# Feed-forward loop of a token mixer: the read of the transposed part moved ahead of the mean square in ScalarE's order

## The chip, the cores and the metric

The kernel runs on one core of a Trainium2 chip. The metric is the time of one execution on the device, in microseconds, as a median over runs. All arithmetic spoken of here is fp32.

## What is computed

An image is made into tokens by four spectral layers (Fourier transform, products of low modes, inverse transform, batch norm, GELU), text tokens are appended, a linear attention block with its residual follows, and last a block of 30 feed-forward steps with a residual. The change lies in these 30 steps only:

```python
def step(h, _):
    h = h + 0.01 * jnp.tanh(h)
    h = h * jax.nn.sigmoid(h)
    h = _layernorm(h, ln_w, ln_b)
    h = jnp.einsum('bsc,dc->bsd', h, W) + b
    return (h, None)
x, _ = jax.lax.scan(step, x, None, length=N_ITERS)
```

There are 32 x 192 = 6144 tokens of 64 channels. They lie in SBUF as 128 partitions x 48 tokens x 64 channels.

## The kernel before

The program is written by hand, engine by engine, with semaphores. First comes the tokenizer with its DRAM scratch, then the attention stage, both in SBUF tiles of their own, and then the feed-forward loop (`tokens_normed` holds its state h). The loop moves no data to or from DRAM.

The 48 tokens of a partition are cut in four parts (PARTS = 4) of 12 tokens, so that every wide instruction is 128 x 768. The count m runs over 30 x 4 = 120 parts, k = m % 4 names the part. The four parts do not depend on each other; part k of the next step needs part k of this one, four counts later. Each engine has a function `slot(m, k)` that issues its share for several parts at different stages, in an order that is fixed by the code, and each of its instructions waits on semaphores:

- ScalarE: `tanh(m)` (L1264, into PSUM, after the bias add of part m - 4 and after the nudge of m - 1 has freed the place), `gate(m)` (L1268, SiLU, after the nudge of m), `read_turned(m - 1)` (L1272, copies the transposed part from PSUM to SBUF, after the transposes of m - 1), `square(m - 1)` (L1276, after that read), `mean_square(m - 2)` (L1281, 12 columns: squares the means that the product left in PSUM, after the square sums of m - 2).
- VectorE: `nudge(m)` (L1425, h + 0.01 tanh h, after the tanh), `rescale(m - 2)`: ten small steps of 12 columns (L1444 to L1453, the inverse square root of the variance, the first after the mean square) and a wide one that scales the product's result (L1456).
- TensorE: `product(m - 1)` (L1185, 24 matmuls by the centered weights, after the read of m - 1 and the rescale of m - 3), `turn(m)` (L1177, 6 transposes, after the gate of m and the read of m - 1), `square_sums(m - 1)` (L1194, 24 small matmuls, after the square of m - 1). The product and the square sums of odd and even parts use different PSUM banks; the transposed part has one place in PSUM.
- GpSimd: the bias add (L1058), after each wide step of VectorE.

Ahead of the loop over 29 steps stand four slots, and behind it one or two, that leave out what doesn't exist yet or any more.

Of the kernel before, what the change touches and what calls it, by code (L numbers as in the profile page):

```python
# [883 lines left out]
def build_mixer(nc, t, hcat, out):  # L884
# [14 lines left out]
    with ExitStack() as ctx:  # L899
# [103 lines left out]
        PARTS = 4  # L1003
# [3 lines left out]
        def grp(x, g):  # L1007
            return x[:, g * 8:g * 8 + 8, :]
# [4 lines left out]
        def pairs(x, g):  # L1013
            return x[:, g * 4:g * 4 + 4, :].rearrange("p i t -> p (i t)")

        @block.sync
        def _(eng):
            tokens = hcat.rearrange("b s c -> (b s) c").rearrange("(t p) c -> p t c", p=128)
            for g in range(NG):
                eng.dma_start(grp(HT, g), tokens[:, g * 8:g * 8 + 8, :]).then_inc(s_ht[g], 16)  # L1020
            eng.wait_ge(s_z, 6)
            for g in range(2):
                a = slice(64 * g, 64 * g + 64)
                for dst, src in ((WQ[a, a], "Wq"), (WKV[a, a], "Wk"), (WKV[a, 128 + 64 * g:192 + 64 * g], "Wv"),
                                 (WMB[a, a], "Wm"), (WF[a, a], "ffn_wt"), (LNW[a, :], "ln_w")):
                    eng.dma_start(dst, t[src]).then_inc(s_in, 16)  # L1026
                eng.dma_start(W1X[a, g, :], t["W1"][0:64, :]).then_inc(s_in, 16)
                eng.dma_start(W1M[a, g, :], t["W1"][64:128, :]).then_inc(s_in, 16)
            for i, n in enumerate(("g1", "b1", "g2", "b2", "ffn_b")):
                eng.dma_start(GB[:, i, :], t[n].broadcast_to((128, C))).then_inc(s_in, 16)  # L1030
            for dst, src in ((W2[:, :], t["W2"]), (ID[:, :], t["ident"]), (MASK[:, :, :], t["heads"]), (HALF[:, :], t["halves"]), (CEN[:, :], t["center"]),
                             (MC[:, :], t["meancol"])):
                eng.dma_start(dst, src).then_inc(s_in, 16)
            eng.dma_start(LNB[:, :], t["ln_b"]).then_inc(s_in, 16)
            eng.wait_ge(s_fin, NG)
            eng.dma_start(out.rearrange("b s c -> (b s) c").rearrange("(t p) c -> p t c", p=128), HT[:, :, :]).then_inc(s_out, 16)
            eng.wait_ge(s_out, 16)
# [176 lines left out]
        @block.scalar  # L1214
        def _(act):
            def squares(n):
                for g in range(NG):
                    act.wait_ge(s_ln[n], g + 1)
                    act.activation(grp(E, g), grp(D, g), ACT.Square).then_inc(s_sq[n], 1)

            squares(0)
            act.wait_ge(s_in, 16 * NIN)
            for g in range(NG):
                act.wait_ge(s_xt, g + 1)
                act.activation(pairs(XNT, g), PS[6 + g % 2][:, :], ACT.Copy).then_inc(s_xte, 1)
            for u in range(2 * NG):
                act.wait_ge(s_kv, u + 1)
                kv = PS[u % 6][:, :].rearrange("p (i k g c) -> p k i g c", i=2, k=2, g=2)
                act.wait_ge(s_z, 7)
                act.activation(VE[:, u * 4:u * 4 + 4, 0:C].rearrange("p (i g) c -> p i g c", g=2), kv[:, 1], ACT.Copy,  # L1230
                               scale=1.0 / L).then_inc(s_ve, 1)
                act.wait_ge(s_kvm, u + 1)
                act.activation(E[:, u * 4:u * 4 + 4, :], E[:, u * 4:u * 4 + 4, :], ACT.Exp).then_inc(s_kx, 1)
            act.wait_ge(s_ve, 12)
            for i in range(2):
                act.activation(VH[:, i, :, :], VE[:, :, :].rearrange("p (m a) c -> p m a c", a=3)[:, :, 1, :], ACT.Copy,
                               scale=HALF[:, i:i + 1]).then_inc(s_ve, 1)
            for g in range(NG):
                act.wait_ge(s_qm, g + 1)
                act.activation(grp(D, g), grp(D, g), ACT.Exp).then_inc(s_qx, 1)  # L1240
            for g in range(NG):
                act.wait_ge(s_mt, g + 1)
                act.activation(pairs(MT, g), PS[6 + g % 2][:, :], ACT.Copy).then_inc(s_mte, 1)
            squares(1)
            for g in range(NG):
                act.wait_ge(s_pt, g + 1)
                act.wait_ge(s_p, NG)
                act.activation(pairs(MT, g), PS[6 + g % 2][:, :], ACT.Copy).then_inc(s_pte, 1)
            for u in range(2 * NG):
                act.wait_ge(s_h, u + 1)  # L1250
                act.activation(HIDT[:, u % 2, (u // 2) * 4:(u // 2) * 4 + 4, :].rearrange("p i t -> p (i t)"),
                               PS[6 + u % 2][:, :], ACT.Relu).then_inc(s_he, 1)
            squares(2)
            squares(3)

            def part(x, k):
                return x[:, k * PT:(k + 1) * PT, :]

            act.preload_act_table_set("silu_and_others")

            def tanh(m, k):
                act.wait_ge(s_r, m + 1)
                act.wait_ge(s_hp, m + HP_CREDIT)
                act.activation(TH, part(XN, k), ACT.Tanh).then_inc(s_th, 1)  # L1264

            def gate(m, k):
                act.wait_ge(s_hp, m + HP_CREDIT + 1)
                act.activation(part(MS, k), part(D, k), ACT.Silu).then_inc(s_s, 1)  # L1268

            def read_turned(m, k):  # L1270
                act.wait_ge(s_ft, m + 1)
                act.activation(MT[:, k * 6:k * 6 + 6, :].rearrange("p i t -> p (i t)"), FT, ACT.Copy).then_inc(s_ftr, 1)  # L1272

            def square(m, k):
                act.wait_ge(s_ftr, m + FTR_CREDIT + 1)
                act.activation(part(E, k).rearrange("p t c -> p (t c)"), MT[:, k * 6:k * 6 + 6, :].rearrange("p i t -> p (i t)"),  # L1276
                               ACT.Square).then_inc(s_s2, 1)

            def mean_square(m, k):
                act.wait_ge(s_ss, m + 1)  # L1280
                act.activation(ST[:, 4, k * PT:(k + 1) * PT].rearrange("p (b j) -> p b j", b=2), FY[k % 2][:, :, :, 64],  # L1281
                               ACT.Square, scale=float(C) ** 0.5).then_inc(s_ms, 1)

            def slot(m, k, one=True, two=True, this=True):
                if this:
                    tanh(m, k)
                if two:
                    mean_square(m - 2, (k - 2) % PARTS)
                if one:
                    read_turned(m - 1, (k - 1) % PARTS)  # L1290
                if this:
                    gate(m, k)
                if one:
                    square(m - 1, (k - 1) % PARTS)

            for k in range(PARTS):
                slot(k, k, one=k > 0, two=k > 1)
            with act.Fori(1, ITERS) as n:
                for k in range(PARTS):
                    slot(PARTS * n + k, k)  # L1300
            slot(PARTS * ITERS, 0, this=False)
            slot(PARTS * ITERS + 1, 1, one=False, this=False)

# [282 lines left out]
```

## Time and profile before

| what | value |
|---|---|
| median of 3 runs | 2994.94 us (2994.13 to 2998.03) |
| the profiled execution's own time | 2994.15 us |
| its span, first to last instruction | 2992.20 us |
| granted TensorE clock, mean of the span | 0.879 |
| TensorE matmul busy | 2150.8 us (72%) |
| VectorE busy | 1887.3 us (63%) |
| ScalarE busy | 1744.7 us (58%) |
| GpSimd busy | 238.4 us (8%) |

These shares are means over the tokenizer (to about 2230 us of the span), the attention stage (to about 2473) and the feed-forward loop (2473 to 2979). For this change the loop's own rows are of use, and they stand in their own section.

### The profile page before, as it was taken

What the parts mean: (1) busy time and instruction counts of PE and PEld (TensorE: products, weight loads), DVE (VectorE), ACT (ScalarE), POOL (GpSimd) and SP (SyncE); (2) the same over time, 40 slices, a digit from 0 to 9 for tenths busy, and PEclk for the clock granted to TensorE, in tenths of its full rate; (3) what the DMA queues carried; (4) which work ended last, traced back from release to release, by engine and by line L of the source; (5) the groups of instructions that cost most, each with busy time, mean ns of one, the idle gap of its engine ahead of it and who ended that gap; (6) DMA issues with size and microseconds to landing.
All of it is one profiled execution on the core that took longest, in us unless ns stands there. A gap on an engine that the chain in (4) does not pass through costs nothing. (4 is left out here: it accounts for less than half of the span.)

```text
span 2992.2 us, 83210 instructions
## 1 busy us (share of the span) xinstructions
PE 2150.8 (72%) x32398; PEld 1359.8 (45%) x32424; DVE 1887.3 (63%) x3327; ACT 1744.7 (58%) x1972; POOL 238.4 (8%) x168
## 2 busy tenths in 40 slices
PE   2556789847878847879847778978874636777775
PEld 0333644425734425645425554432223425666665
DVE  4455467688556768657669747750006767888887
ACT  2333534356656757657666656759983116777775
POOL 0000000000000000000000000000000003444443
PEclk9778989978989978989979889989997669999999
DMA  5444569877558977458887468874431000000000
GB/s 182 156 151 159 226 234 311 302 242 256 210 194 294 317 251 259 173 219 295 296 279 259 144 239 301 310 252 155 153 113 31 1 0 1 0 0 0 0 0 21
DMA packets 198103, 522.78 MB, mean 175 GB/s; under 512 B 43293, under 2 KB 46493, under 8 KB 189725
## 3 DMA queue, kind: packets, MB, share of 16 engines
q1 hardware_dynamic: 187660, 485.74, 47.5%
q10 hardware_dynamic: 9216, 33.56, 2.9%
q8 instruction: 110, 1.80, 0.2%
q0 software_dynamic: 1072, 1.32, 0.1%
q14 instruction: 45, 0.36, 0.0%
HBM read 348.28 MB, written 173.28 MB: 174 GB/s over the span
## 5 line engine op out<-in xcount | busy, mean ns | idle before, releaser
L586 ACT ACTIVATE y_in<-y_in,bn_scale_shift 128x1024 f32<-128x1024 f32 x448 | 548.4, 1235 | 133.1 <-DMA y_in<-y_scratch 121.9
L628 ACT ACTIVATE row_modes<-ps,layer_params 128x1024 f32<-128x1024 f32 x256 | 285.0, 1113 | 376.0 <-PE ps L482 365.0
L751 DVE STREAM_TRANSPOSE arena<-y_in 128x1024 f32<-128x1024 f32 x256 | 306.0, 1223 | 199.9 <-ACT y_in L578 140.5
L390 PE MATMUL ps<-arena,c_w_forward 32*32 32x512 f32 x4096 | 206.5, 826 | 255.0 <-DVE mode_weights L758 131.0
L482 PEld LDWEIGHTS ps<-c_w_inverse,arena 64*128 64x128 f32 x4096 | 271.3, 202 | 229.7 <-issue 229.7
L476 PE MATMUL ps<-y_in,pointwise_w 64*64 64x512 f32 x2048 | 300.9, 656 | 82.3 <-DVE arena L793 73.6
L482 PE MATMUL ps<-c_w_inverse,arena 64*128 64x128 f32 x4096 | 322.4, 301 | 0.0
L799 DVE BATCH_NORM_STATS2 bn_stats<-row_modes 128x512 f32 (+1 forms) x256 | 172.4, 674 | 235.2 <-ACT row_modes L628 235.2
L793 DVE STREAM_TRANSPOSE arena<-ps 128x512 f32<-128x512 f32 x256 | 248.6, 1043 | 92.9 <-PE ps L461 90.8
L1185 PE MATMUL pm<-w_ffn_centered,message_t 128*64 128x130 f32 x2880 | 187.4, 280 | 117.7 <-ACT message_t L1272 117.7
L1058 POOL TENSOR_TENSOR tokens_normed<-tokens_normed,ffn_bias 128x768 f32<-128x768 f32 x120 | 216.8, 1806 | 516.5 <-DVE tokens_normed L1456 516.5
L390 PEld LDWEIGHTS ps<-arena,c_w_forward 32*32 32x32 f32 x4096 | 63.1, 120 | 338.6 <-issue 333.4
L1185 PEld LDWEIGHTS pm<-w_ffn_centered,message_t 128*64 128x64 f32 x2880 | 157.9, 137 | 128.4 <-ACT message_t L1272 128.4
L189 POOL DMA_DIRECT2D token_scratch<-arena x32 | 17.2, 537 | 2219.3 <-DVE arena L881 2215.9
L461 PE MATMUL ps<-arena,c_h_inverse 64*64 64x512 f32 x1024 | 151.9, 663 | 46.5 <-DVE arena L793 43.1
L593 ACT ACTIVATE modes<-ps 128x512 f32 (+1 forms) x128 | 127.0, 1097 | 99.5 <-PE ps L405 90.9
L800 DVE BATCH_NORM_STATS2 bn_stats<-row_modes 128x512 f32 (+1 forms) x256 | 172.8, 675 | 0.0
L435 PE MATMUL ps<-arena,mode_weights 128*64 128x64 f32 x4096 | 136.6, 228 | 40.5 <-DVE arena L774 16.9
L578 ACT ACTIVATE y_in<-ps,fc_b 128x1024 f32<-128x1024 f32 x64 | 71.3, 1113 | 154.0 <-PE ps L372 154.0
L435 PEld LDWEIGHTS ps<-arena,mode_weights 128*64 128x64 f32 x4096 | 130.6, 143 | 46.5 <-issue 23.6
L476 PEld LDWEIGHTS ps<-y_in,pointwise_w 64*64 64x64 f32 x2048 | 69.0, 140 | 181.0 <-issue 179.8
L551 PE MATMUL ps<-y_in,fc_w 64*128 64x512 f32 x512 | 130.8, 627 | 27.7 <-ACT arena L702 22.7
(167 smaller groups left out, 3368.3 us busy)
## 6 DMA issues: line engine op xcount, KB each, us to landing
y_in<-y_scratch SPq DMA_DIRECT2D x512, 512.0 KB, 5.1
mode_weights<-in_modew SPq DMA_DIRECT2D x64, 1024.0 KB, 7.3
y_scratch<-row_modes SPq DMA_DIRECT2D x256, 256.0 KB, 4.3
y_scratch<-row_modes SPq DMA_DIRECT2D x512, 128.0 KB, 4.5
y_scratch<-y_in ACTq DMA_DIRECT2D x64, 512.0 KB, 3.6
mode_weights<-x_parts SPq DMA_DIRECT2D x96, 72.0 KB
x_parts<-modes SPq DMA_DIRECT2D x12, 192.0 KB, 2.6
modes<-in_x SPq DMA_DIRECT2D x4, 384.0 KB, 6.4
```

The costliest lines, as they stand in the source:

```text
L390: last = pe.matmul(ps1[cb][32 * j:32 * j + 32, :], C1[row, wh, :], xts[i][row, j * 32:j * 32 + 32, wh, n * 16:n * 16 + 16], start=(wh == 0 ...
L435: last = pe.matmul(PS[i * 2 + u][kyh * 64:kyh * 64 + 64, at:at + 64], WM[:, 1 - i, m * 64:m * 64 + 64], XC[i][:, m, :, :].rearrange("p f b ...
L476: pe.matmul(psY[k % 2][64 * s:64 * s + 64, hh * 512:hh * 512 + 512], PW[64 * bp:64 * bp + 64, 64 * s:64 * s + 64], YC[64 * bp:64 * bp + 64 ...
L482: last = pe.matmul(psY[k % 2][:, at:at + 128], s4s[i][64 * hh:64 * hh + 64, k * 4 + r, :], C4[64 * hh:64 * hh + 64, :], start=False, stop= ...
L586: act.activation(YC[:, k % 4, :], YC[:, k % 4, :], ACT.Gelu, bias=SS[:, 1:2], scale=SS[:, 0:1]).then_inc(s_hc, 1)
L628: act.activation(YO[k % 4], psY[k % 2][:, :], ACT.Identity, bias=PRM[:, 2:3]).then_inc(s_ye, 1)
L751: dve.transpose(XT[i][:, k * CH:k * CH + CH], YC[:, k % 4, :]).then_inc(s_xt, 1)
L793: dve.transpose(S4[i].rearrange("p (r m) -> p m r", r=32)[:, m:m + 16, :], psS[g % 2].rearrange("p (m zk) -> p m zk", zk=32)).then_inc(s_s ...
L799: dve.bn_stats(BN[:, ds(q * 16 + k * 2, 1), :].rearrange("p a s -> p (a s)"), YO[k % 4][:, 0:512])
L800: dve.bn_stats(BN[:, ds(q * 16 + k * 2 + 1, 1), :].rearrange("p a s -> p (a s)"), YO[k % 4][:, 512:1024]).then_inc(s_bn, 1)
L1058: eng.tensor_tensor(x, x, bias, ALU.add).then_inc(s_r, 1)
L1185: pe.matmul(PM[half * 64:half * 64 + 64, FYA[k % 2][i]:FYA[k % 2][i] + 130], MT[:, k * 6 + i, half * 64:half * 64 + 64], RW[:, :, :].rearr ...
```

## The change

In ScalarE's slot the call of `read_turned` stands ahead of the call of `mean_square`. Both keep their waits, their operands and the parts they work on. The other engines' code is untouched.

```diff
             def slot(m, k, one=True, two=True, this=True):
                 if this:
                     tanh(m, k)
+                if one:
+                    read_turned(m - 1, (k - 1) % PARTS)
                 if two:
                     mean_square(m - 2, (k - 2) % PARTS)
-                if one:
-                    read_turned(m - 1, (k - 1) % PARTS)
                 if this:
                     gate(m, k)
                 if one:
```

ScalarE, one slot inside the loop before the change (`pm` is the PSUM tile, `message_t` the transposed part in SBUF, `row_stats` the small statistics):

```order
L1264 ACTIVATE pm<-tokens_normed 128x768
L1281 ACTIVATE row_stats<-pm 128x12
L1272 ACTIVATE message_t<-pm 128x768
L1267 REGISTER_ALU
L1268 ACTIVATE message<-centered 128x768
L1276 ACTIVATE work<-message_t 128x768
```

The same slot of the changed kernel:

```order
L1264 ACTIVATE pm<-tokens_normed 128x768
L1272 ACTIVATE message_t<-pm 128x768
L1281 ACTIVATE row_stats<-pm 128x12
L1267 REGISTER_ALU
L1268 ACTIVATE message<-centered 128x768
L1276 ACTIVATE work<-message_t 128x768
```

The mean square now stands between the read and the gate; the distance of the gate, the square and the tanh from each other is as before.

ScalarE, the end of the loop and the last two slots behind it, as one piece of the difference:

```order
 L1298 REGISTER_ALU
 L1298 COMPARE_AND_BRANCH
-L1281 ACTIVATE row_stats<-pm 128x12
-L1272 ACTIVATE message_t<-pm 128x768
+L1272 ACTIVATE message_t<-pm 128x768
+L1281 ACTIVATE row_stats<-pm 128x12
 L1276 ACTIVATE work<-message_t 128x768
 L1281 ACTIVATE row_stats<-pm 128x12
```

The read of the last part (m = 119) moves ahead of the mean square of the part before; the last mean square stays where it is.

## Rows read from the trace of the kernel before

**Rows 1.** Busy time by stretches: engine busy (instructions), TensorE's granted clock, DMA share, GB/s

```profile
2320.00:2400.00 80.00, 53.23 (x239) 35.43 (x240) 55.57 (x82) 14.29 (x25) 0.00 (x0) 0.69 0.00 1
2477.00:2483.00 6.00, 5.10 (x49) 4.10 (x48) 1.40 (x2) 2.98 (x4) 0.00 (x0) 0.54 0.00 0
2600.00:2700.00 100.00, 76.36 (x1308) 66.05 (x1310) 85.07 (x293) 73.98 (x123) 43.41 (x25) 1.00 0.00 0
```

**Rows 2.** Waits between 2600 and 2700 us: total, times, longest us

```profile
POOL tokens_normed L1058 <- DVE tokens_normed L1456: 58.2, 25, 2.3
...
ACT row_stats L1281 <- PE pm L1194: 26.0, 24, 1.1
PE pm L1185 <- ACT message_t L1272: 24.5, 25, 1.0
DVE pm L1444 <- ACT row_stats L1281: 7.4, 24, 0.3
```

**Rows 3.** Timeline of one slot: start us, duration us, engine, line, operation, idle before it

```profile
2603.29 0.18 ACT L1281 ACTIVATE row_stats<-pm 128x12 f32<-128x12 f32 x1 [1.08 <-PE pm L1194]
2603.37 0.81 ACT L1272 ACTIVATE message_t<-pm 128x768 f32<-128x768 f32 x1
2603.50 0.18 DVE L1444 TENSOR_TENSOR pm<-pm,row_stats 128x12 f32<-128x12 f32 x1 [0.31 <-ACT row_stats L1281]
...
2604.06 0.84 ACT L1268 ACTIVATE message<-centered 128x768 f32<-128x768 f32 x1
...
2604.23 1.55 PE L1185 MATMUL pm<-w_ffn_centered,message_t 128*64 128x130 f32 x24 [0.98 <-ACT message_t L1272]
2604.35 0.18 DVE L1448 TENSOR_TENSOR pm<-pm,row_stats 128x12 f32<-128x12 f32 x1
2604.43 0.16 DVE L1449 TENSOR_TENSOR row_stats<-pm,row_stats 128x12 f32<-128x12 f32 x1
...
2604.79 0.84 ACT L1276 ACTIVATE work<-message_t 128x768 f32<-128x768 f32 x1
...
2605.47 0.96 DVE L1456 TENSOR_TENSOR tokens_normed<-pm,row_stats 128x768 f32<-128x768 f32 x1
2605.52 0.82 ACT L1264 ACTIVATE pm<-tokens_normed 128x768 f32<-128x768 f32 x1
...
2605.71 0.87 PE L1177 MATMUL pm<-c_identity,message 128*128 128x128 f32 x6
2606.37 0.96 DVE L1425 SCALAR_TENSOR_TENSOR centered<-pm,tokens_normed 128x768 f32<-128x768 f32 x1
...
2606.51 0.87 PE L1194 MATMUL pm<-c_halves,work 128*64 128x2 f32 x24
2606.51 1.81 POOL L1058 TENSOR_TENSOR tokens_normed<-tokens_normed,ffn_bias 128x768 f32<-128x768 f32 x1 [2.33 <-DVE tokens_normed L1456]
2607.42 0.18 ACT L1281 ACTIVATE row_stats<-pm 128x12 f32<-128x12 f32 x1 [1.08 <-PE pm L1194]
...
2607.64 0.18 DVE L1444 TENSOR_TENSOR pm<-pm,row_stats 128x12 f32<-128x12 f32 x1 [0.31 <-ACT row_stats L1281]
```

**Rows 4.** Timeline of the loop's first slots

```profile
2473.91 0.96 DVE L1425 SCALAR_TENSOR_TENSOR centered<-pm,tokens_normed 128x768 f32<-128x768 f32 x1 [0.96 <-ACT pm L1264]
2474.90 0.84 ACT L1268 ACTIVATE message<-centered 128x768 f32<-128x768 f32 x1 [1.02 <-DVE centered L1425]
...
2475.80 1.54 PE L1177 MATMUL pm<-c_identity,message 128*128 128x128 f32 x6 [22.34 <-ACT message L1268]
...
2477.37 0.81 ACT L1272 ACTIVATE message_t<-pm 128x768 f32<-128x768 f32 x1 [0.93 <-PE pm L1177]
...
2478.24 2.87 PE L1185 MATMUL pm<-w_ffn_centered,message_t 128*64 128x130 f32 x24 [0.90 <-ACT message_t L1272]
...
2483.63 0.18 DVE L1444 TENSOR_TENSOR pm<-pm,row_stats 128x12 f32<-128x12 f32 x1 [2.29 <-ACT row_stats L1281]
```

**Rows 5.** Timeline at the loop's end: VectorE's first small step of the last part

```profile
2974.55 0.18 DVE L1444 TENSOR_TENSOR pm<-pm,row_stats 128x12 f32<-128x12 f32 x1 [0.25 <-ACT row_stats L1281]
```

## The prediction

> **What bounds the kernel now.** I looked first at stretches of the span with their granted clock, then at the waits inside the feed-forward loop, then at one slot of the loop instruction by instruction, and last at the loop's first slots, where less work is queued and single waits stand alone.
>
> The change touches only the feed-forward loop. There TensorE runs at a granted clock of 1.00, its upper level of 2.4 GHz, and no engine is full: in 100 us TensorE is busy 76.4, VectorE 85.1, ScalarE 74.0 and GpSimd 43.4 us [rows 1]. So something is waiting in a circle. The waits name four: in that stretch TensorE's product waits for ScalarE's read of the transposed part, ScalarE's mean square waits for TensorE's square sums, VectorE's first small step waits for the mean square, and GpSimd's bias add waits for VectorE [rows 2]. The longest of each is 1.0, 1.1, 0.3 and 2.3 us.
>
> The slot shows how they close [rows 3]. One mean square starts at 2603.29, the next at 2607.42, so a slot is **4.13 us**. Follow it from the read of the transposed part (L1272, 2603.37): it lasts 0.81, and 0.05 later the product starts (L1185, 2604.23). 1.48 later the transposes start (L1177, 2605.71), 0.80 later the square sums (L1194, 2606.51), which take 0.87. 0.04 after their end the mean square starts (L1281, 2607.42), and 0.08 behind it stands the next read. The sum is 0.81 + 0.05 + 1.48 + 0.80 + 0.87 + 0.04 + 0.08 = 4.13: the whole slot. This circle sets the pace.
>
> One link of it is no need of the data. The read waits only for the transposes, which end at 2605.71 + 0.87 = 2606.58, but the mean square of the part before stands ahead of it in ScalarE's queue and waits for square sums that TensorE does after the transposes. The read is thus held from about 2606.6 until 0.08 behind the mean square of 2607.42, while TensorE has nothing to do. That a read can follow its transposes at once is seen in the first slot, where no mean square is queued: transposes 2475.80 + 1.54 = 2477.34, read at 2477.37, 0.03 later [rows 4].
>
> **The change, part by part.** Nothing is added or removed: 120 reads and 120 mean squares swap places, with their waits; no DMA is issued by either, and no other engine's order changes. Slot numbers m are those of the part being read by tanh.
>
> *TensorE and ScalarE.* The circle loses the square sums (0.80 + 0.87 replaced by the transposes' own 0.87), and the mean square: read 0.81 + 0.05, product 1.48, transposes 0.87, 0.03 to the read = **3.24 us**. If nothing else held, that would be the slot.
>
> *VectorE.* It does each slot one nudge (L1425) and one rescale, ten small steps and a wide one (L1456). The first small step (L1444) to the wide one takes 2605.47 - 2603.50 = 1.97; from the wide one's start to the nudge's 2606.37 - 2605.47 = 0.90; both last 0.96, so a wide instruction's successor starts 0.06 before its end. Now the nudge is followed by 0.31 us of idling, for the mean square [rows 3]. With that gone, I take the 0.90 for the nudge's successor too: 1.97 + 0.90 + 0.90 = **3.77 us**. The trace does not show L1444 directly behind a nudge. Bounds: between two small steps without a wait the overlap is 0.10 (L1448 and L1449: 0.18 long, 0.08 apart), which makes 0.86 and a slot of 3.73; with no overlap and a semaphore's 0.04 it is 1.00 and 3.87. The nearest row is the wide instruction followed by a wide one, hence 0.90.
>
> *Is all else in time for 3.77?* Put the nudge of part m at 0. It ends at 0.96; the first small step for m-2 starts at 0.90, its wide step at 2.87 until 3.83, the next nudge at 3.77. ScalarE: gate at 0.99 (0.03 behind the nudge [rows 4]); square 0.73 later, 1.72; tanh 0.73 later, 2.45, until 3.27; the next nudge could start at 3.31 and is wanted at 3.77. TensorE: the gate ends at 1.83, the transposes start 0.06 later [rows 4] at 1.89 and end at 2.76; the read could start at 2.79, but ScalarE is free of the tanh only 0.71 after its start, at 3.16. Then the mean square, 0.69 behind the read, at 3.85; its square sums ran 2.69 to 3.56, so it waits for the read ahead of it and not for TensorE. It releases L1444 0.21 later, at 4.06, wanted at 3.77 + 0.90 = 4.67. The product starts at 3.16 + 0.86 = 4.02 and gives way at 5.50, before the next transposes are wanted at 5.66. GpSimd: bias add 0.08 behind the wide step [rows 3], 3.91 to 5.72; the tanh that needs it, two slots on, is at 2.45 + 3.77 = 6.22. The slacks are 0.46, 0.61, 0.16 and about 0.45 us, all positive. What is late next is VectorE itself: the loop is bound by its own work, and its 0.31 us of idling plus 0.06 of overlap are the whole gain per slot (4.13 - 3.77 = 0.36). The other 0.5 us that TensorE and ScalarE could give stay unused.
>
> *Is the mean square made later by its new place?* It stands behind a read that now starts 0.9 us earlier and takes 0.69 of ScalarE's queue. The circle through it has two slots: read 0.69, mean square to L1444 0.21, rescale 2.87, nudge to gate 0.99, gate to transposes 0.90, transposes to read 0.90: 6.56, or 3.28 a slot, under 3.77. So it costs nothing while VectorE bounds.
>
> *The sum.* L1444 first runs at 2483.63 [rows 4] and for the last part at 2974.55 [rows 5]: 490.92 us for 119 steps. In the new order the first is not earlier, since its square sums are not. Then 2.87 to the fourth nudge, 116 x 3.77 = 437.32 to the last nudge, and a tail: L1444 for the last but one 3.82 behind that nudge (square sums to 3.57, mean square 3.61), the last 2.87 later. Together 446.88. The gain is 490.92 - 446.88 = **44.0 us**. The tokenizer, the attention stage and the last adds stay as they are. The profiled execution took 2994.15 us (span 2992.20), 0.8 below the median of the runs; 2994.15 - 44.0 = **2950.1 us**. With the bounds of the successor's start the sum is 2950.1 - 117 x 0.04 = 2945.4 and 2950.1 + 117 x 0.10 = 2961.8.
>
> **Rivals.**
>
> 1. *VectorE's pipe empties first.* If the first small step starts only at the nudge's end, 0.96 instead of 0.90, the slot is 3.83 and the time 2950.1 + 117 x 0.06 = 2957.1. For it: this pair is never seen back to back. Against it: the nudge starts 0.06 before the end of the wide step ahead of it [rows 3], and both carry a wait. The Trainium skill, "VectorE: DVE Perf Modes", section "The DRAIN you can't avoid", says that the next operation cannot start until the pipe has emptied, though one that isn't held starts earlier; its first half is this rival, and the row sides with the second.
>
> 2. *GpSimd's bias add comes late.* VectorE and GpSimd both have more to do at once, and the tanh needs the bias add. It takes 1.81 us, with 0.45 to spare, so it decides from about 2.3 us. The circle spans four slots: were it twice as long (3.6), 1.35 / 4 = 0.34 a slot would be lost again, 2950.1 + 40 = 2990. Against it: its rows read 1.81 beside the same VectorE work today.
>
> 3. *Nothing moves.* The read's earlier place is worth nothing if the transposes' real end is later than the modelled one, so that the read starts at the old time: 2994. Against it: the 0.03 of the first slot.
>
> 4. **Slower: TensorE's clock falls.** TensorE's one stop of 0.98 us a slot becomes several short ones, about 0.5 before the product, and one before the transposes. If these cost it its upper level, the circle through it becomes, by the first slots' rows at 0.54 of full clock [rows 1, 4]: 0.86 + 2.87 + 1.54 + 0.03 = 5.30 us, 1.53 above 3.77. From 44 / 1.53 = 29 slots of the 120 at 1.2 GHz on, the kernel is slower than now; with half of them it is 2950 + 60 x 1.53 = 3042. Against it: the clock is 1.00 with a stop of 0.98 in each slot, 0.69 where TensorE was busy 53 of 80 us in much longer stretches of work and rest [rows 1], and its busy share rises from 76% to 76.4 x 4.13 / 3.77 = 84%. The Trainium skill, "TensorE: Matmul & The Clock Gate", section "A second HAM failure mode: psum-queue depth-cycling", warns that short idles between groups of matmuls can make the clock swing between its levels; in these rows it does not.
>
> **How the numbers follow.** Forecast (VectorE full, 3.73 to 3.80 us a slot) 0.74; rival 1, with a semaphore's delay at its far end, 0.12; rival 2 0.06; rival 3 0.03; rival 4 0.05. The range takes the forecast and rival 1 with the bounds of the unknown start, 2945 to 2962. A measurement of this kernel tells about 0.2%, 6 us, from no change; cases 1 and 2 and the forecast are faster by more: 0.92 faster, 0.03 the same, 0.05 slower.
>
> **What would show it.** In the profile after: L1281 every 3.77 us, not 4.13; no idling before L1444; L1444 0.90 behind the nudge (0.96: rival 1); the read 0.69 ahead of the mean square; ScalarE's wait moved to the gate, for the nudge; TensorE busy 84% at clock 1.00. I am wrong if VectorE still idles before L1444 or the nudge, if the clock is below 1.00 in the loop, or if the bias add is named as the releaser of the tanh.

## The result

The changed kernel takes 2940.9 us (median of 4 runs, 2937.8 to 2943.5) against 2994.5 us of the kernel before (4 runs). The ratio is 0.982 with a 95% interval of 0.9806 to 0.9834, so it is faster by 1.7 to 1.9%. The forecast was 2950.1 in a range of 2945 to 2962: the direction was right, the gain of 53.6 us larger than the 44.0 forecast, and the time lies 4.1 us below the range.

The profiled execution took 2943.11 us, its span is 2941.1 us. VectorE's first small step of the first and of the last part, from the timeline after (they answer to [rows 4, 5]):

```profile
2485.55 0.18 DVE L1444 TENSOR_TENSOR pm<-pm,row_stats 128x12 f32<-128x12 f32 x1 [2.29 <-ACT row_stats L1281]
```

```profile
2923.53 0.17 DVE L1444 TENSOR_TENSOR pm<-pm,row_stats 128x12 f32<-128x12 f32 x1
```

From the first L1444 to the last it is 2923.53 - 2485.55 = 437.98 us, where it was 490.92 before: 52.94 us less. The loop began 1.92 us later than before (2485.55 against 2483.63), which is the tokenizer and the attention stage, not the change: 2994.15 - 52.94 + 1.92 = 2943.13 us. So the whole difference lies in the loop, and the excess over the forecast too: 446.88 was forecast for this stretch, 8.90 us more than it took.

One slot after, from the timeline (start, duration, engine, line), to be laid beside [rows 3]:

```profile
2602.12 0.96 DVE L1456 TENSOR_TENSOR tokens_normed<-pm,row_stats 128x768 f32<-128x768 f32 x1
2602.50 0.79 ACT L1272 ACTIVATE message_t<-pm 128x768 f32<-128x768 f32 x1
2603.00 0.95 DVE L1425 SCALAR_TENSOR_TENSOR centered<-pm,tokens_normed 128x768 f32<-128x768 f32 x1
2603.16 1.82 POOL L1058 TENSOR_TENSOR tokens_normed<-tokens_normed,ffn_bias 128x768 f32<-128x768 f32 x1 [1.88 <-DVE tokens_normed L1456]
2603.19 0.17 ACT L1281 ACTIVATE row_stats<-pm 128x12 f32<-128x12 f32 x1
...
2603.34 1.55 PE L1185 MATMUL pm<-w_ffn_centered,message_t 128*64 128x130 f32 x24 [0.49 <-ACT message_t L1272]
2603.86 0.17 DVE L1444 TENSOR_TENSOR pm<-pm,row_stats 128x12 f32<-128x12 f32 x1
2603.98 0.84 ACT L1268 ACTIVATE message<-centered 128x768 f32<-128x768 f32 x1 [0.62 <-DVE centered L1425]
...
2604.73 0.83 ACT L1276 ACTIVATE work<-message_t 128x768 f32<-128x768 f32 x1
...
2604.88 0.87 PE L1177 MATMUL pm<-c_identity,message 128*128 128x128 f32 x6
...
2605.46 0.80 ACT L1264 ACTIVATE pm<-tokens_normed 128x768 f32<-128x768 f32 x1
...
2605.68 0.87 PE L1194 MATMUL pm<-c_halves,work 128*64 128x2 f32 x24
2605.82 0.96 DVE L1456 TENSOR_TENSOR tokens_normed<-pm,row_stats 128x768 f32<-128x768 f32 x1
2606.20 0.79 ACT L1272 ACTIVATE message_t<-pm 128x768 f32<-128x768 f32 x1
2606.69 0.95 DVE L1425 SCALAR_TENSOR_TENSOR centered<-pm,tokens_normed 128x768 f32<-128x768 f32 x1
...
2606.89 0.17 ACT L1281 ACTIVATE row_stats<-pm 128x12 f32<-128x12 f32 x1
...
2607.56 0.17 DVE L1444 TENSOR_TENSOR pm<-pm,row_stats 128x12 f32<-128x12 f32 x1
```

The nudges (L1425) follow each other by 3.69 us, where a slot was 4.13. The read of the transposed part (L1272) now starts at 2602.50, ahead of the mean square (L1281) at 2603.19; what it stands behind is the tanh and no longer the square sums. No wait is listed in front of VectorE's L1444, which had 0.31 us of idling before it. ScalarE waits once, at the gate. That is what the waits say too:

```profile
POOL tokens_normed L1058 <- DVE tokens_normed L1456: 52.4, 28, 1.9
ACT message L1268 <- DVE centered L1425: 17.2, 28, 0.6
...
PE pm L1185 <- ACT message_t L1272: 13.3, 27, 0.5
PEld pm L1177 <- ACT message L1268: 6.0, 27, 0.2
```

ScalarE's wait for the square sums (1.1 us a slot in [rows 2]) and VectorE's for the mean square (0.3) are gone, TensorE's for the read has fallen from 1.0 to 0.5, and a new one of 0.6 stands at ScalarE's gate, which costs nothing as VectorE, for which it waits, is full. The 0.2 in front of the transposes' weight loads is a wait for that gate. The busy time of 100 us of the loop, with the columns of [rows 1]:

```profile
2600.00:2700.00 100.00, 86.74 (x1468) 73.86 (x1466) 91.64 (x326) 83.10 (x136) 49.44 (x28) 1.00 0.00 0
```

VectorE is at 91.6 of 100 us by busy time; most of the rest is the 0.03 us behind each small step, in which the next waits for its result. TensorE is at 86.7, its clock at 1.00.

### The profile page after: what moved, and what is told of

It reads as the page before. It is cut to its first block and busy times, and to the rows that moved or that the text cites. A ratio compares the mean times of both kernels' runs of the same rounds, so it can differ in the third digit from the quotient of the medians.

```text
span 2941.1 us, 83236 instructions
## 1 busy us (share of the span) xinstructions
PE 2160.0 (73%) x32424; PEld 1360.7 (46%) x32424; DVE 1870.6 (64%) x3327; ACT 1749.4 (59%) x1972; POOL 240.1 (8%) x168
## 5 line engine op out<-in xcount | busy, mean ns | idle before, releaser
L405 PEld LDWEIGHTS ps<-c_h_forward,mode_weights 128*64 128x64 f32 x4096 | 129.8, 143 | 48.3 <-issue 40.3
```

## The experiments

Eleven kernels were run. Each one's length of a slot is the mean distance of VectorE's nudges over 10 to 14 slots from 2600 us on (from 2600 to 2900 us for the two kernels whose slots differ from each other); "the time" is one execution, or a median where an interval is given. Theory A is that a slot was set by the circle through the read (4.13 us) and is now set by VectorE.

### What was mis-sized: an extra small step in the old order

```diff
+                do(dve.scalar_tensor_tensor(out=root, in0=p, scalar=a0, in1=y, op0=ALU.add, op1=ALU.mult))
                 do(dve.scalar_tensor_tensor(out=root, in0=p, scalar=a0, in1=y, op0=ALU.add, op1=ALU.mult))
```

> The order of before, with one small step of VectorE done twice in each rescale (0.21 us a slot). Theory A (the pace is set by the circle read, product, transposes, square sums, mean square; VectorE idles 0.31 us a slot): the slot stays at 4.13 us, the time within 3 us of before, and the idling before L1444 falls to about 0.1. Rival (VectorE's chain is part of the circle): 4.34 us a slot, 25 us longer. On the mis-sized term: if in the trace of before the tanh and not VectorE's own queue released the nudge, the nudge now follows the wide step by 0.87 or 0.88 us and lasts 0.945, as in the changed kernel; if the distance belongs to the old order, it stays at 0.90 and 0.957.

A slot is 4.133 us, as before; the time, 2998.7, is 4.7 us above the 2994.0 of the kernel before, which includes a loop that begins 4.4 us later (its first mean square is at 2487.8, 2483.4 before). The slot's length did not change: the step was free. And the timeline of this kernel shows the distance that the sum rested on:

```profile
2601.63 0.82 ACT L1264 ACTIVATE pm<-tokens_normed 128x768 f32<-128x768 f32 x1
2601.78 0.96 DVE L1457 TENSOR_TENSOR tokens_normed<-pm,row_stats 128x768 f32<-128x768 f32 x1
...
2602.66 0.95 DVE L1425 SCALAR_TENSOR_TENSOR centered<-pm,tokens_normed 128x768 f32<-128x768 f32 x1
...
2603.53 0.18 ACT L1281 ACTIVATE row_stats<-pm 128x12 f32<-128x12 f32 x1 [1.08 <-PE pm L1194]
...
2603.74 0.18 DVE L1444 TENSOR_TENSOR pm<-pm,row_stats 128x12 f32<-128x12 f32 x1
```

The wide step (L1457 in this kernel) starts at 2601.78, the nudge at 2602.66: 0.88, and it lasts 0.95, although ScalarE's order is the old one. The tanh had ended at 2602.45. In the kernel before the same distance is 0.90 because the tanh ended at 2605.52 + 0.82 = 2606.34, and the nudge started 0.03 behind it, at 2606.37 [rows 3]. So the 0.90 was a wait for the tanh, not VectorE's own pace.

### The same step in the new order

> The changed order with the same extra small step. Theory A (VectorE is full): 3.695 + 0.21 = 3.90 us a slot, the time 25 us above the changed kernel, about 2966. Rival B (another circle, with waits not seen, sets 3.70): the step is covered, the slot stays near 3.70 and the time near 2941.

3.900 us a slot and 2962.7 us. The step that was free before now costs 0.207 us a slot. VectorE is the bound.

### One small step fewer, in the new order and in the old

```diff
-                do(dve.tensor_tensor(v, FS[k % 2][0], q, ALU.subtract))
-                do(dve.tensor_scalar(v, v, 0.0, C * EPS, ALU.max, ALU.add))
+                do(dve.scalar_tensor_tensor(out=v, in0=FS[k % 2][0], scalar=C * EPS, in1=q, op0=ALU.add, op1=ALU.subtract))
```

> The changed order with the first two small steps made one: v = (sum + 64 eps) - q, without the clamp at zero, which the reference does not have. Theory A (VectorE is full, next circle at 3.24 to 3.31 us): 3.695 - 0.21 = 3.485 us a slot, 25 us under the changed kernel, about 2916. Rival B: the slot stays near 3.70, about 2941.

3.484 us a slot and 2916.6 us (median of 5), a ratio to the kernel before of 0.9742 (0.9729 to 0.9756). It is 24 us under the changed kernel and the fastest of the study that leaves no step of the normalisation out. (The clamp at zero goes with the fold.)

> The kernel before, with the first two small steps made one, so VectorE has 0.21 us less to do a slot. Theory A (VectorE isn't in the circle that sets the old pace): 4.13 us a slot and the time within 4 us of before, where the same edit took 25 us off the changed kernel; VectorE's idling grows, and the nudge is again released by the tanh. Rival (a shorter VectorE chain helps in either order): 3.92 us a slot, 25 us less.

4.133 us a slot and 2992.8 us beside 2991.6 of the kernel before: nothing. The timeline of this one shows the tanh as releaser in the open, as the wide step is now earlier:

```profile
2600.02 0.96 DVE L1455 TENSOR_TENSOR tokens_normed<-pm,row_stats 128x768 f32<-128x768 f32 x1
2600.29 0.82 ACT L1264 ACTIVATE pm<-tokens_normed 128x768 f32<-128x768 f32 x1
...
2601.14 0.96 DVE L1425 SCALAR_TENSOR_TENSOR centered<-pm,tokens_normed 128x768 f32<-128x768 f32 x1 [0.16 <-ACT pm L1264]
```

The nudge is 1.12 behind the wide step and again 0.03 behind the tanh's end. The four runs together, one step more and one fewer in either order, are the test of theory A: 0, 0, +0.21 and -0.21 us a slot.

### Three small steps fewer

The fold, and

```diff
-                do(dve.scalar_tensor_tensor(out=p, in0=p, scalar=a2, in1=us, op0=ALU.add, op1=ALU.mult))
-                do(dve.scalar_tensor_tensor(out=p, in0=p, scalar=a1, in1=us, op0=ALU.add, op1=ALU.mult))
```

> The changed order with three small steps fewer: the fold, and two steps of the polynomial for the inverse root left out, so part of the normalisation is not computed. VectorE alone would need 3.695 - 0.63 = 3.07 us a slot (2867). Theory A with its next circle (read, product, transposes 3.24; or the one over two slots through the mean square, 3.28 to 3.31): 3.24 to 3.31 us, 45 to 54 us under the changed kernel, about 2890, and VectorE idles again. Rival: no such circle, 3.07.

3.304 us a slot and 2895.2 us, in a kernel that leaves out part of the inverse root and so does not compute the layer norm: the size was in the expected span, but the circle is none of those that were named. The timeline:

```profile
2602.19 0.96 DVE L1425 SCALAR_TENSOR_TENSOR centered<-pm,tokens_normed 128x768 f32<-128x768 f32 x1
...
2603.18 0.84 ACT L1268 ACTIVATE message<-centered 128x768 f32<-128x768 f32 x1 [0.16 <-DVE centered L1425]
...
2603.93 0.83 ACT L1276 ACTIVATE work<-message_t 128x768 f32<-128x768 f32 x1
...
2604.67 0.80 ACT L1264 ACTIVATE pm<-tokens_normed 128x768 f32<-128x768 f32 x1
...
2605.49 0.96 DVE L1425 SCALAR_TENSOR_TENSOR centered<-pm,tokens_normed 128x768 f32<-128x768 f32 x1 [0.15 <-ACT pm L1264]
```

Nudge to gate 0.99, gate to square 0.75, square to tanh 0.74, and from the tanh's start to the nudge 0.82: 3.30. This is a circle over one slot through ScalarE's queue and VectorE's nudge, and the nudge is released by the tanh again. It is the next bound, 0.39 us under the changed kernel's slot.

### The square sums put back into the circle by TensorE

```diff
                 if previous:
                     product(m - 1, (k - 1) % PARTS)
+                if previous:
+                    square_sums(m - 1, (k - 1) % PARTS)
                 if this:
                     turn(m, k)
-                if previous:
-                    square_sums(m - 1, (k - 1) % PARTS)
```

In the old order of ScalarE:

> The kernel before, with ScalarE's old order, but TensorE does the square sums ahead of the next transposes, so that the mean square is released 0.8 us earlier. Theory A (what counts is the circle through the read): the transposes now stand behind product and square sums, and the circle is read 0.86 + product 1.48 + square sums 0.87 + transposes 0.87 + 0.03 = 4.11 us; the slot stays at 4.10 to 4.15, the time near 2994, and ScalarE's wait moves from the mean square to the read. Rival (the late mean square itself was what cost): the slot falls towards VectorE's 3.70, about 2942.

4.035 us a slot and 2989.6 us. The waits in the loop:

```profile
PE pm L1185 <- ACT message_t L1272: 22.5, 25, 0.9
ACT message_t L1272 <- PE pm L1177: 15.3, 25, 0.6
ACT row_stats L1281 <- PE pm L1194: 6.5, 25, 0.3
```

The mean square's wait fell from 1.1 to 0.3 us, and the read's own wait of 0.6 took its place. Freeing the mean square alone gave 0.1 us a slot, not 0.44. The slot is 0.07 under the 4.11 of the expectation, since the transposes start 0.79 behind the square sums' start (2601.73 to 2602.52) and not at their end: read to product 0.87, then 1.46 to the square sums, 0.79 to the transposes, their 0.88 and 0.03 to the read are 4.03. From VectorE's first L1444 to its last it is 491.48 us all the same, against 490.92 in the kernel before, although 119 slots of 0.10 would be 12 less: five of the loop's first slots took 6.42 us each, at a clock of 0.64 between 2480 and 2520 us, where the kernel before had 0.97. That the whole time is 4 us shorter is the loop's start, which is 5.2 us earlier here (first L1444 at 2478.45).

In the new order of ScalarE:

> The changed order on ScalarE, with TensorE's square sums ahead of the transposes. Theory A (the circle through the read counts, and the change worked by taking the square sums out of it): with the square sums back in it by TensorE's own queue, the circle is 0.86 + 1.48 + 0.87 + 0.87 + 0.03 = 4.11 us, and the gain of the change is gone: 4.11 to 4.17 us a slot, 2991 to 2998. Rival (ScalarE's order alone makes the gain): 3.70 and 2941.

4.106 us a slot. The time, 3000.1 us, is longer than this slot gives, since again the loop's first slots took 6.42 us and more each (clock 0.56 between 2480 and 2520 us, 1.00 from 2520 to 2600). Why the clock rose later in these two kernels was not tried. The waits:

```profile
ACT message_t L1272 <- PE pm L1177: 25.4, 24, 1.1
PE pm L1185 <- ACT message_t L1272: 22.5, 25, 0.9
```

So the new order of ScalarE is worth nothing (it is 0.07 us a slot slower) where TensorE's order keeps the square sums between one read and the next. The gain comes from both together: the square sums must lie beside the read, and the read must not wait for them. In this kernel they start 1.54 behind the product and not 1.46, as they wait for the square, which stands behind the mean square and the gate.

### The two neighbouring places

```diff
                 if one:
                     read_turned(m - 1, (k - 1) % PARTS)
+                if this:
+                    gate(m, k)
                 if two:
                     mean_square(m - 2, (k - 2) % PARTS)
-                if this:
-                    gate(m, k)
```

> The changed order with the mean square one place further back, behind the gate. Theory A: the gate waits for the nudge, so the mean square of m-2 starts only 0.99 + 0.74 behind the nudge of m and VectorE's first small step another 0.2 behind it, 1.93 instead of 0.86 behind the nudge: 3.695 + 1.07 = 4.76 us a slot, about 2941 + 126 = 3067, slower than before, with VectorE idle before L1444. Rival (the place of the mean square is of no matter, as it had 0.6 us to spare): 3.70 and 2941.

4.766 us a slot and 3067.5 us; the mean square, behind a gate that waits for the nudge, holds VectorE for 1.0 us:

```profile
ACT message L1268 <- DVE centered L1425: 26.7, 21, 1.7
DVE pm L1444 <- ACT row_stats L1281: 20.6, 21, 1.0
```

```profile
2600.00:2700.00 100.00, 85.60 (x1110) 73.72 (x1110) 72.92 (x253) 65.17 (x105) 38.20 (x21) 0.78 0.00 0
```

One place too far costs more than the change gained. TensorE's clock is 0.78 in this stretch, though TensorE is not in the circle here: the slot is as long as the sum made from rows at full clock.

The read one place further forward:

```diff
+                if one:
+                    read_turned(m - 1, (k - 1) % PARTS)
                 if this:
                     tanh(m, k)
-                if one:
-                    read_turned(m - 1, (k - 1) % PARTS)
```

> The changed order with the read one place further forward, ahead of the tanh of the next part. Theory A: the tanh, which had 0.4 us to spare ahead of VectorE's nudge, now stands behind a read that waits for the transposes; the circle is nudge to gate 1.0, gate to transposes 0.90, transposes to read 0.90, read 0.69, tanh 0.84: 4.3 us a slot, about 2941 + 75 = 3016. Rival (the earlier the read the better): 3.70 or less.

4.548 us a slot and 3042.0 us, slower than expected. Slot by slot it is 4.35 us in most, and 5.0 to 5.2 in one of four (17 of 66). The busy time of three slots, cut at the starts of GpSimd's bias add:

```profile
2610.38:2614.73 4.35, 3.22 (x54) 2.75 (x54) 3.48 (x12) 3.19 (x6) 1.82 (x2) 1.00 0.00 0
2614.73:2619.07 4.34, 4.28 (x43) 3.80 (x44) 3.48 (x12) 2.39 (x5) 1.81 (x1) 0.61 0.00 0
2619.07:2624.22 5.15, 3.71 (x72) 3.13 (x68) 3.48 (x12) 4.00 (x7) 1.81 (x1) 1.00 0.00 0
```

The first is 4.35 at clock 1.00. In the next TensorE's clock is 0.61 and it is busy for 4.28 of 4.34 us, and the slot behind it is 5.15: the product that starts at 2614.79 takes 2.82 us instead of 1.55, the transposes behind it end later, the read waits 1.03 us for them instead of 0.23, and the tanh stands behind the read. So the mechanism had its expected size of 4.35, and the rest is the clock.

### GpSimd

```diff
-                eng.tensor_tensor(x, x, bias, ALU.add).then_inc(s_r, 1)
+                eng.wait_ge(s_r, PARTS + m)
+                eng.tensor_tensor(SCR[:, :, :], x, bias, ALU.add).then_inc(s_pp, 1)
+                eng.wait_ge(s_pp, m + 1)
+                eng.tensor_tensor(x, SCR[:, :, :], bias, ALU.add).then_inc(s_r, 1)
```

> The changed order with GpSimd adding the bias twice one behind the other, by way of a scratch tile (so the result holds the bias twice), about 3.7 us a slot instead of 1.82. The bias add ends 0.48 us before its tanh now. Theory A: 1.9 - 0.5 = 1.4 us too late over a circle of four slots, which at a longer slot also takes the other waits with it: about 4.2 us a slot, 3000 us, with the bias add as releaser of the tanh. Rival (GpSimd is under the slot's length anyway, so nothing changes): 3.70.

4.486 us a slot and 3040.0 us, in a kernel whose result holds the bias twice; single slots take from 3.8 to 5.0 us. The tanh (L1269 in this kernel) waits for GpSimd:

```profile
ACT pm L1269 <- POOL tokens_normed L1063: 17.7, 23, 1.5
POOL scratch_sum L1061 <- DVE tokens_normed L1461: 17.3, 18, 1.3
```

The releaser is the expected one; the size was 0.3 us a slot too low. TensorE's clock was 0.85 between 2600 and 2700 us; how much of the 0.3 is the clock and how much GpSimd was not told apart.

### Two inputs from SBUF

```diff
-                do(dve.tensor_tensor(u, t, y, ALU.mult), wait=False)
                 do(dve.tensor_tensor(us, t, y, ALU.mult))
-                do(dve.scalar_tensor_tensor(out=p, in0=u, scalar=a3, in1=us, op0=ALU.add, op1=ALU.mult))
+                do(dve.scalar_tensor_tensor(out=p, in0=us, scalar=a3, in1=us, op0=ALU.add, op1=ALU.mult))
```

on top of the fold, with the semaphore's count of steps one lower.

> The folded kernel without the second copy of a product: the small step that made it in PSUM goes (0.09 us), and the step behind it takes both inputs from one SBUF tile. Theory A: 3.485 - 0.09 = 3.395 us a slot, 10 us under the folded kernel, about 2907. Rival B: a step with two SBUF inputs gets in the way of the bias add, which ends about 1.98 us behind the nudge's start, while this step would start at 1.70; about 0.28 is lost and 0.09 gained: 3.68 us a slot, about 2940, and the step, or the bias add, shows a longer time or a gap. The Trainium skill, "SBUF — State Buffer", section "Who interferes with whom", says that a VectorE instruction with two SBUF inputs contends with a GpSimd instruction that reads SBUF, which is this rival.

3.557 us a slot and 2926.3 us (median of 5; ratio to before 0.977, 0.9751 to 0.979), 10 us slower than with the step left in. The kernel before was itself 2.4 us slower beside this one; by the slots' lengths the loss is 119 x 0.073 = 8.7 us. The timeline:

```profile
2601.64 1.82 POOL L1058 TENSOR_TENSOR tokens_normed<-tokens_normed,ffn_bias 128x768 f32<-128x768 f32 x1 [1.74 <-DVE tokens_normed L1454]
...
2602.96 0.17 DVE L1447 TENSOR_TENSOR row_stats<-pm,row_stats 128x12 f32<-128x12 f32 x1
2603.17 0.33 DVE L1448 SCALAR_TENSOR_TENSOR pm<-row_stats 128x12 f32<-128x12 f32 x1
...
2603.53 0.18 DVE L1449 SCALAR_TENSOR_TENSOR pm<-pm,row_stats 128x12 f32<-128x12 f32 x1
```

The loop's first such step, before GpSimd has any bias add to do (its first starts at 2484.27), and the last one, where the bias add comes later:

```profile
2482.38 0.18 DVE L1448 SCALAR_TENSOR_TENSOR pm<-row_stats 128x12 f32<-128x12 f32 x1
...
2903.97 1.80 POOL L1058 TENSOR_TENSOR tokens_normed<-tokens_normed,ffn_bias 128x768 f32<-128x768 f32 x1 [1.74 <-DVE tokens_normed L1454]
...
2904.63 1.17 DVE L1448 SCALAR_TENSOR_TENSOR pm<-row_stats 128x12 f32<-128x12 f32 x1
```

The step that reads SBUF twice (L1448) takes 0.33 us, where its like take 0.18; it ends at 2603.50, 0.04 behind the bias add's end at 2603.46. With no bias add beside it, it takes 0.18. The last one starts at 2904.63 and takes 1.17 us, until 2905.80, 0.03 behind the end of a bias add at 2905.77. So such a step, once started beside the bias add, is held until the add ends, however long that is. The Trainium skill, "SBUF — State Buffer", section "Who interferes with whom", says that a VectorE instruction with two SBUF inputs contends with a GpSimd instruction that reads SBUF. The trace agrees.

The expectation had this cost at 0.28 us a slot, the stretch from the step's start to the add's end. It is 0.15 (0.33 - 0.18), as the step ends 0.04 behind the add's end and not another 0.18 behind it. That is 0.07 us a slot lost on balance, about half-way between the two expectations: the second copy in PSUM costs 0.09 us and saves 0.16.

## Why the prediction was wrong in its size

- **The old bound** was right: a circle of 4.13 us with the mean square ahead of the read in it. Moving VectorE's load by 0.21 us either way changed nothing in the old order, and putting the square sums back between the product and the transposes undid the change's gain.
- **The new bound** was right: VectorE, without idling before L1444. A small step more or fewer makes the new order's slot 0.21 us longer or shorter.
- **All else in time** was right: with the nudge at 2603.00 as zero, the tanh starts at 2.46 (2.45 forecast), the read at 3.20 (3.16), the mean square at 3.89 (3.85), the product at 4.04 (4.02), the transposes at 1.88 (1.89) and the bias add at 3.86 (3.91).
- **The term that failed** is VectorE's length of a slot, 1.97 + 0.90 + 0.90 = 3.77. Measured it is 1.96, 0.87 or 0.88, and 0.86 or 0.87, together 3.69, and 117 x (3.77 - 3.693) = 9.0 us is the whole excess. The step of the prediction that was false is "so a wide instruction's successor starts 0.06 before its end", which took 2606.37 - 2605.47 = 0.90 for VectorE's own pace. The nudge in those rows had been released by the tanh, which ended at 2606.34. No idling was listed before it, as the wide step ended only at 2606.43. The kernel with an extra step in the old order shows 0.88 as soon as the tanh is early.
- **The range** failed with it: its low end let L1444 follow the nudge by 0.86, which is what it does, but kept the 0.90 for the other pair as if it were known, and kept 1.97. These 0.03 to 0.04 us are 4 us over 117 slots, as much as the time lies below the range; the 2.2 us by which the median lies below the profiled execution and the 1.9 us by which the loop began later nearly cancel.
- **The rivals.** The pipe that empties first did not come: VectorE's next instruction starts 0.86 to 0.88 us behind the wide one, not 0.96. Of the two sentences of the Trainium skill, "VectorE: DVE Perf Modes", section "The DRAIN you can't avoid", these rows agree with the second, that a next instruction that isn't held starts earlier. "Nothing moves" did not come either, as the read starts ahead of the mean square. GpSimd's bias add is in time by 2605.46 - 2604.98 = 0.48 us, and it decides when doubled. The clock did not fall in the changed kernel, but it did in the steady part of three experiments.
- **The next bound** was named as 3.28 us, through the mean square. It is 3.30 through gate, square, tanh and nudge, a circle that the prediction did not list. It lies under VectorE's 3.69, so it made no difference to the time.

## What to carry to other kernels

In an engine's in-order queue, an instruction that waits for late work should not stand ahead of one whose input is ready and on which the other engines' next round depends. Add up each circle of waits, and expect the gain to end at the next longest one; here 0.44 of the 0.89 us by which the circle was shortened (4.13 to 3.24). Before a distance between two instructions is taken as an engine's own pace, lay the end of what the second one waits for beside its start: a wait that ends while the engine is still busy with the last instruction is listed as no idling at all.

## What the runs showed of the hardware

- An instruction whose wait is over before its engine is free shows a slightly shorter duration: the nudge 945 ns in the changed kernel and 947 in that with an extra step in the old order, against 957 in the kernel before; L1281 169 ns in the changed kernel against 180, L1444 168 against 179 (medians).
- TensorE's granted clock fell in the loop of three kernels with longer slots: 0.78 (4.77 us a slot), 0.90 (4.55) and 0.85 (4.49) between 2600 and 2700 us, while it was 1.00 in this stretch for all kernels with 4.13 us or less. TensorE's single stops were 1.45 us before the product in the first of them and 0.98 in the kernel before. In the kernel with the read ahead of the tanh the low clock itself lengthened the slots; in the first it did not. Why it fell there and stayed up in the kernel before was not tried.
- The VectorE step with two SBUF inputs took 178 ns with no GpSimd add beside it. Started beside one, it ended 0.03 to 0.04 us behind the add's end: 330 ns as a median, and up to 1174 ns. Steps with one input from PSUM took about 180 ns beside the same add.
